# One step of four line recurrences for both batches at once, seeded into PSUM

## What was changed

One step now takes both batches together: the high parts, low parts and states are tiles of both, and a matmul has 2 x 256 columns. PSUM holds four slots of one line each. ScalarE (down, right; two lines ahead) or VectorE (up, left; three lines ahead) writes the incoming line plus bias into a slot, for the way down with the normalisation in the same instruction, and all nine matmuls add to it, with no start flag. ScalarE casts `hi` out of PSUM behind the three high matmuls; VectorE subtracts `hi` from the finished slot, which gives `lo`; GpSimd adds `hi` and `lo` to the state that is stored. TensorE issues the high matmuls of line k + 1 ahead of the low ones of line k. The tiles `rough` and `ps_low` are gone, `hi` has four buffers, `lo` two. `lay` runs two lines later than it did. Semaphores are one for both batches. Below is the core of the diff; most of the removed lines stand in the kernel above, and edits of indices are left out.

```diff
+    LAG = 2
+    ACT_AHEAD = 2
+    DVE_AHEAD = 3
+    HIS, LOS, SLOTS = 4, 2, 4
...
-            return ctx.enter_context(nc.psum_tensor(name, [PP, B, 512], F32))
+            return ctx.enter_context(nc.psum_tensor(name, [PP, SLOTS, B, LP], F32))
...
-        hi = sb("hi", [PP, B, 2, LP + 2], F32R)
-        lo = sb("lo", [PP, B, LP + 2], F32R)
+        hi = sb("hi", [PP, HIS, B, LP + 2], F32R)
+        lo = sb("lo", [PP, LOS, B, LP + 2], F32R)
         ring = sb("ring", [PP, RING, B, LP])
         gn1_scale, gn1_bias = sb("gn1_scale", [PP, B]), sb("gn1_bias", [PP, B])
...
+        ps, gn_ps = psum("scan_ps"), ctx.enter_context(nc.psum_tensor("gn1_ps", [PP, 2, B], F32))
 
         edges_clear, between_clear = sem("edges_clear"), sem("between_clear")
...
+        def high_of(k):
+            return hi[:, k % HIS, :, 1:LP + 1]
+        def low_of(k):
+            return lo[:, k % LOS, :, 1:LP + 1]
+        def arrived(engine, way, g, s, k, kept):
+            if kept and KEPT[way][s]:
+                if way == "up" and s == 1 and k == T - 1:
+                    engine.wait_ge(skipped_in, 16)
+            elif k == 0:
+                engine.wait_ge(loaded[way][s], landed(way, g, s))
+        def slot_free(engine, way, g, k, kept):
+            if not (way == "down" and kept and k < SLOTS):
+                engine.wait_ge(lo_ready, states0(way) + T * g + k - SLOTS + 1)
+        def high_free(engine, way, g, k, first):
+            if not (way == "down" and first and k < HIS):
+                engine.wait_ge(state_done, states0(way) + T * g + k - HIS + 1)
...
+                def slot(k):
+                    return ps[:, k % SLOTS]
+                def high_products(way, g, k):
+                    pe.wait_ge(seeded[way], seeds0(way) + T * g + k + 1)
+                    pe.wait_ge(hi_ready, states0(way) + T * g + k)
+                    for shift in range(3):
+                        last = nc.tensor.matmul(slot(k), w_hi[:, TAPS_OF[way], shift], hi[:, (k - 1) % HIS, :, shift:shift + LP],
+                                                start=False, stop=False, skip_group_check=True)
+                    last.then_inc(conv_done, 1)
+                def low_products(way, g, k):
+                    pe.wait_ge(hi_ready, states0(way) + T * g + k + 1)
+                    for shift in range(3):
+                        nc.tensor.matmul(slot(k), w_lo[:, TAPS_OF[way], shift], hi[:, (k - 1) % HIS, :, shift:shift + LP],
+                                         start=False, stop=False, skip_group_check=True)
+                    pe.wait_ge(lo_ready, states0(way) + T * g + k)
+                    for shift in range(3):
+                        last = nc.tensor.matmul(slot(k), w_hi[:, TAPS_OF[way], shift], lo[:, (k - 1) % LOS, :, shift:shift + LP],
+                                                start=False, stop=shift == 2, skip_group_check=True)
+                    last.then_inc(low_done, 1)
+                def steps(way, g, first=False, last=False):
+                    for k in range(2 * T):
+                        if not (last and k == 2 * T - 1):
+                            high_products(way, g, k + 1)
+                        if not (first and k == 0):
+                            low_products(way, g, k)
...
+                pe.wait_ge(edges_clear, 1)
+                for j in range(SLOTS):
+                    nc.tensor.matmul(slot(j), w_hi[:, 0, 0], hi[:, 0, :, 0:LP], start=True, stop=False, skip_group_check=True
+                                     ).then_inc(slots_set, 1)
...
+                def seed(way, g, s, k, kept=False, bare=False):
+                    arrived(v, way, g, s, k % T, kept)
+                    slot_free(v, way, g - s, k, kept)
+                    to, of = ps[:, k % SLOTS], line(way, s, k % T, kept)
+                    if bare:
+                        ins = nc.vector.tensor_copy(to, of)
+                    else:
+                        ins = nc.vector.tensor_scalar(to, of, b_sb[:, TAPS_OF[way]:TAPS_OF[way] + 1], None, ALU.add)
+                    ins.then_inc(dve_seeded, 1)
+                def steps(way, g, first=False, last=False):
+                    for k in range(2 * T):
+                        done = states0(way) + T * g + k
+                        v.wait_ge(hi_ready, done + 1)
+                        if not (first and k == 0):
+                            v.wait_ge(low_done, convs0(way) + T * g + k)
+                        if not (way == "down" and first and k < LOS):
+                            v.wait_ge(state_done, done - LOS + 1)
+                        nc.vector.tensor_tensor(low_of(k), ps[:, k % SLOTS], high_of(k), ALU.subtract).then_inc(lo_ready, 1)
+                        if way in laid:
+                            ahead = k + DVE_AHEAD
+                            if ahead < 2 * T:
+                                seed(way, g + ahead // T, ahead // T, ahead, first)
+                            elif not last:
+                                seed(way, g + ahead // T, ahead // T - 2, ahead - 2 * T)
+                for way in WAYS:
...
+            @block.gpsimd
+            def _(pool):
                 def room(way, g, s, k, kept):
...
+                def steps(way, g, kept=False):
+                    for k in range(2 * T):
                         s = k // T
...
+                        room(way, g + s, s, k % T, kept)
+                        pool.wait_ge(hi_ready, states0(way) + T * g + k + 1)
+                        pool.wait_ge(lo_ready, states0(way) + T * g + k + 1)
+                        nc.gpsimd.tensor_tensor(state(way, s, k), high_of(k), low_of(k), ALU.add).then_inc(state_done, 1)
...
+                def seed(way, g, s, k, kept=False, bare=False):
+                    arrived(act, way, g, s, k % T, kept)
+                    slot_free(act, way, g - s, k, kept)
+                    to, of = ps[:, k % SLOTS], line(way, s, k % T, kept)
+                    if way == "down":
+                        shift = gn1_bias if bare else down_shift
+                        for b in range(B):
+                            ins = nc.scalar.activation(to[:, b], of[:, b], ACT.Identity, bias=shift[:, b:b + 1], scale=gn1_scale[:, b:b + 1])
+                    elif bare:
+                        ins = nc.scalar.copy(to, of)
+                    else:
+                        ins = nc.scalar.activation(to, of, ACT.Identity, bias=b_sb[:, TAPS_OF[way]:TAPS_OF[way] + 1], scale=1.0)
+                    ins.then_inc(act_seeded, 1)
+                def behind(way, g, k):
+                    at = k - LAG - LEAD - (k - LAG) % LEAD
+                    gone, s = (g + at // T, at // T) if at >= 0 else (g - 1, 1)
+                    for half in range(2):
+                        lay_block(way, gone, s, at % T, 2 * ((k - LAG) % LEAD) + half, 2 * LEAD)
                 def steps(way, g, first=False, last=False):
...
+                        if first and k == 0:
+                            act.wait_ge(seeded[way], seeds0(way) + 1)
+                        else:
+                            act.wait_ge(conv_done, convs0(way) + T * g + k)
+                        high_free(act, way, g, k, first)
+                        nc.scalar.copy(high_of(k), ps[:, k % SLOTS]).then_inc(hi_ready, 1)
+                        if way in laid:
+                            if not (first and k < LEAD + LAG):
+                                behind(way, g, k)
+                        else:
+                            ahead = k + ACT_AHEAD
+                            if ahead < 2 * T:
+                                seed(way, g + ahead // T, ahead // T, ahead, first)
+                            elif not last:
+                                seed(way, g + ahead // T, ahead // T - 2, ahead - 2 * T)
```

More of the change, by code:

```diff
@@ L1172, in scans @@
         off, gm = sb("gn1_off", [PP, B]), sb("gn1_gm", [PP, B])
-        ps, ps_low, gn_ps = psum("scan_ps"), psum("scan_ps_low"), psum("gn1_ps")
+        down_shift = sb("down_shift", [PP, B])
+        ps, gn_ps = psum("scan_ps"), ctx.enter_context(nc.psum_tensor("gn1_ps", [PP, 2, B], F32))
         edges_clear, between_clear = sem("edges_clear"), sem("between_clear")
@@ L1179, in scans @@
             sem("gn1_sum_ready"), sem("gn1_root_ready"), sem("gn1_scale_ready"), sem("gn1_step"))
[L1181 to L1186, removed]
+        slots_set, conv_done, low_done = sem("slots_set"), sem("conv_done"), sem("low_done")
+        hi_ready, state_done, lo_ready = sem("hi_ready"), sem("state_done"), sem("lo_ready")
+        act_seeded, dve_seeded = sem("act_seeded"), sem("dve_seeded")
+        seeded = {"down": act_seeded, "up": dve_seeded, "right": act_seeded, "left": dve_seeded}
         loaded = {way: [sem(f"{way}_loaded{s}") for s in range(2)] for way in WAYS}
@@ L1196, in convs0, with seeds0 @@
             return (W - 1) * WAYS.index(way)
+        def seeds0(way):
+            return W * (WAYS.index(way) // 2)
         def arriving(way, s):
@@ L1208, in landed, with line @@
```

(122 more changed lines are left out.)

1 line of the change is left out of this document (removed).

## What the kernel has to compute

```python
def _conv1d(x, w, b):
    y = jax.lax.conv_general_dilated(x, w, window_strides=(1,), padding=[(2, 2)], ...)
    return y + b[None, :, None]
def step(w, b):
    def f(carry, inp):
        nxt = inp + _conv1d(carry, w, b)
        return (nxt, nxt)
    return f
_, d_rest = jax.lax.scan(step(down_w, down_b), d0, xs[1:])      # down
_, u_rest = jax.lax.scan(step(down_w, down_b), u0, seq)         # up
_, r_rest = jax.lax.scan(step(right_w, right_b), r0, ws[1:])    # right
_, l_rest = jax.lax.scan(step(left_w, left_b), l0, R[Ww - 2::-1])  # left
...
x = x + _L1_conv_ref(_gn(x), ...)
```

## Where the time went without the edit

| | before |
|---|---|
| median of 3 runs | 10238.47 us (10228.02 to 10239.95) |
| span of the profiled execution | 10244.7 us |
| TensorE busy | 9248.3 us (90%) |
| VectorE busy | 7669.6 us (75%) |
| ScalarE busy | 6283.6 us (61%) |
| GpSimd busy | 2991.7 us (29%) |
| TensorE's idle time before the high product | 30.7 us of the span |
| DMA | 2101.31 MB, mean 205 GB/s |

### Profiler output for the unedited kernel

The page is one execution under the profiler, slowest core; times in us unless marked ns, Lnnn a source line. Parts: engine busy times, 40 slices in busy tenths (PEclk is TensorE's granted clock), DMA queues, the critical chain, the costliest instruction groups (busy, mean ns, idle before and its releaser), DMA issues. The chain is left out here.

```text
span 10244.7 us, 212155 instructions
## 1 busy us (share of the span) xinstructions
PE 9248.3 (90%) x72264; PEld 8910.2 (87%) x72264; DVE 7669.6 (75%) x15539; ACT 6283.6 (61%) x11050; POOL 2991.7 (29%) x4335
## 2 busy tenths in 40 slices
PE   3999999999999999999899999999999999999100
PEld 3999999999999997777699999999999999999100
DVE  8888888777777775666677777777899987777323
ACT  3777777777777775444466668999633346666000
POOL 0000000000000000000166666666666666666000
PEclk9999999999999999999899999999999999999555
DMA  8888887666666666999889896777766657777999
GB/s 269 168 170 168 168 170 143 131 129 133 136 131 135 135 131 150 291 278 293 235 191 195 203 195 191 219 210 217 210 205 217 211 184 200 196 203 188 370 433 401
DMA packets 770603, 2101.31 MB, mean 205 GB/s; under 512 B 58976, under 2 KB 633728, under 8 KB 674256
## 3 DMA queue, kind: packets, MB, share of 16 engines
q1 hardware_dynamic: 629824, 1744.21, 66.6%
q0 software_dynamic: 34304, 151.01, 5.7%
q10 hardware_dynamic: 106368, 204.76, 5.6%
HBM read 1344.55 MB, written 754.97 MB: 205 GB/s over the span
## 5 line engine op out<-in xcount | busy, mean ns | idle before, releaser
L1542 ACT CAST hi<-rough 112x256 fp32r<-112x256 f32 x4096 | 1666.2, 407 | 1414.4 <-DVE rough L1455 1362.8
L1375 PE MATMUL scan_ps<-hi,scan_high 112*112 112x256 f32 x12264 | 2122.7, 282 | 30.7 <-ACT hi L1542 30.7
L1455 DVE SCALAR_TENSOR_TENSOR rough<-scan_ps,scan_bias,lines 112x256 f32<-112x256 f32 x4086 | 2136.4, 523 | 18.4 <-issue 14.0
L1386 PE MATMUL scan_ps_low<-lo,scan_high 112*112 112x256 f32 x12264 | 2136.1, 283 | 0.9 <-POOL lo L1487 0.7
L1381 PE MATMUL scan_ps_low<-hi,scan_low 112*112 112x256 f32 x12264 | 2123.9, 282 | 0.0
L463 PE MATMUL conv_ps<-tap_low,x_high 128*128 128x432 f32 (+2 forms) x6144 | 1905.4, 310 | 0.0
L463 PE MATMUL conv_ps<-tap_high,x_low 128*128 128x432 f32 (+2 forms) x6144 | 1904.0, 310 | 0.0
L463 PE MATMUL conv_ps<-tap_high,x_high 128*128 128x432 f32 (+2 forms) x6144 | 1882.0, 306 | 11.7 <-DVE x_edge L659 7.3
L1375 PEld LDWEIGHTS scan_ps<-hi,scan_high 112*112 112x112 f32 x12264 | 1695.0, 176 | 32.0 <-ACT hi L1542 31.5
L1386 PEld LDWEIGHTS scan_ps_low<-lo,scan_high 112*112 112x112 f32 x12264 | 1685.7, 176 | 6.3 <-POOL lo L1487 2.1
L1381 PEld LDWEIGHTS scan_ps_low<-hi,scan_low 112*112 112x112 f32 x12264 | 1684.1, 176 | 0.0
(11 more groups left out here) (142 smaller groups left out, 11625.5 us busy)
## 6 DMA issues: line engine op xcount, KB each, us to landing
raw<-x SPq DMA_DIRECT2D x764, 256.0 KB, 5.0
d_rows<-lines SPq DMA_DIRECT2D x32, 3584.0 KB, 30.4
u_cols<-lines SPq DMA_DIRECT2D x64, 1792.0 KB, 13.3
r_cols<-lines SPq DMA_DIRECT2D x32, 3584.0 KB, 24.3
lines<-u_cols SPq DMA_DIRECT2D x31, 3584.0 KB, 16.5
lines<-r_cols SPq DMA_DIRECT2D x30, 3584.0 KB, 16.6
lines<-d_rows SPq DMA_DIRECT2D x30, 3360.0 KB, 15.7
v_blocks<-xs ACTq DMA_DIRECT2D x128, 768.0 KB, 4.5
```

Of the source, the lines that this page charges most:

```text
L1375: last = nc.tensor.matmul(ps[:, b, 0:LP], high[:, shift], hi[:, b, (k - 1) % 2, shift:shift + LP], start=shift == 0, stop=shift == 2)
L1386: last = nc.tensor.matmul(ps_low[:, b, 0:LP], high[:, shift], lo[:, b, shift:shift + LP], start=False, stop=shift == 2)
L1455: nc.vector.scalar_tensor_tensor(rough[:, b, k % 2], ps[:, b, 0:LP], bias, line(way, s, k % T, b, kept), ALU.add, ALU.add).then_inc(rough_ ...
L1542: nc.scalar.copy(hi[:, b, k % 2, 1:LP + 1], rough[:, b, k % 2]).then_inc(hi_ready[b], 1)
```

## Forecast, written ahead of the run

TensorE was taken as the bound: nine matmuls of 512 columns make a line 2.10 us instead of 2.14, 0.04 us less, some 75 us over 2048 lines, with the rest hidden. Expected 10165 us, between 10095 and 10290.

## Timing with the edit

About level: a run takes 0.48% less time than it did.

The kernel takes 10183.23 us (median of 4 runs, 10182.32 to 10184.16) where it took 10238.56 us beside it: the ratio is 0.9952, with a 95% interval of 0.9939 to 0.9965. That is 55 us less by the medians. The profiled executions differ by a little more, 10182.5 us after against 10244.7 us before.

The account below looks back on a forecast made before the run.

Parts of the forecast that it names:

- TensorE binds where the change acts: Recurrences: TensorE has no idle time in the settled stretch; 18 matmuls of 118.8 ns make a line 2.14 us.
- A column costs 0.45 ns, and hardly anything is fixed: TensorE's matmuls: 0.45 to 0.46 ns a column, read from the convolution; halving their number saves nearly no fixed cost.
- the forecast's own prices: TensorE's matmuls: 118.8 ns for 256 columns, 233 ns extended to 512; a line 2.10 us after.
- The other engines fit below 2.10 us a line: Each line: VectorE's low part 0.85 us, GpSimd's sum 1.38, ScalarE's cast 0.81 at most; up just hidden.
- the bound of 0.81 us: ScalarE's cast of 512 columns: at most 0.81 us, from twice the rows of 256 columns.
- that of the high products: Chain of three high matmuls 0.70 us, drain 0.16, cast 0.8: about 1.8 us with handovers; it fits.
- the 2.12 us that I had as the most: ScalarE in the up way: cast beside two copies of 0.65 us, at most 2.12 us, taken as just hidden.
- The rival of the prediction: PSUM-ScalarE-TensorE handovers do not fit: line 2.25 us in all four ways, about 10460 us; slower by over 0.2% had 0.22.

## Review

### Why the prediction was right, and where it was not

The forecast was 10165 us, faster, between 10095 and 10290. Measured were 10183 us, 55 us less than before, where the forecast had some 75.

**The main cause.** TensorE is the bound of the recurrences before and after, and its time is set by the columns that pass through it, not by the number of matmuls. The change halves the matmuls and keeps the columns. In the settled stretches a matmul of 256 columns costs 118.8 ns, one of 512 costs 234.1 ns, so merging two saves 3.5 ns, nine times a line: 0.031 us, and 64 us over 2048 lines. With the matmuls alone cut back to 256 columns, and all else of the change kept, the kernel took 10245.07 us, 62 us more than with 512 columns and 0.12% above the kernel before. The new structure (seeds in PSUM, one semaphore for both batches, VectorE's line sum gone) therefore brings no gain of its own over the whole kernel. Nor was it the weight loads, one for each matmul, that set the 118.8 ns, though the profile has them busy all the time before: in the convolution, at the same clock, matmuls of 144 columns start 112 ns apart with larger weights (128x128 against 112x112), and matmuls of 96 columns 85 ns apart with weights of 128x96.

**TensorE binds where the change acts.** Right: taking a third of its matmuls away (the products of the low weights) made the kernel 493 us faster. But for one way it was not the whole truth. In the way right VectorE stood close behind TensorE before, which I did not read. The windows of before in down, right and left, and VectorE's two groups in right (count, busy us, mean ns):

```profile
5500.00:6000.00 500.00, 500.00 (x4205) 499.95 (x4204) 395.52 (x934) 342.20 (x701) 322.28 (x468) 1.00 0.89 199
...
7500.00:8000.00 500.00, 500.00 (x4181) 498.88 (x4180) 461.88 (x930) 189.27 (x465) 320.94 (x465) 1.00 0.65 210
8500.00:9000.00 500.00, 499.92 (x4205) 499.05 (x4204) 390.82 (x935) 341.63 (x701) 322.21 (x467) 1.00 0.75 198
```

```profile
L1455 DVE SCALAR_TENSOR_TENSOR rough<-scan_ps,scan_bias,lines 112x256 f32<-112x256 f32 x465 | 303.2, 652 | 1.9 <-issue 1.9
L1460 DVE TENSOR_TENSOR lines<-scan_ps_low,rough 112x256 f32<-112x256 f32 x465 | 197.5, 425 | 36.2 <-DVE rough L1455 1.0
```

Right reads its lines with a stride, and the first operation takes 652 ns there, where it takes 479 in the other ways. VectorE was busy 461.88 of the 500 us, 92%, and TensorE's matmuls stood 119.6 ns apart, not 118.8. This way gained the most, 20.7 us against 12.7 to 16.2 in the others. With the rest of the change kept and the matmuls cut back to 256 columns, VectorE was busy 128.65 of 400 us in right, a matmul took 119.1 ns, and the way 1099.7 us where it took 1104.1 before. So about 4 us of this way's gain come from the new structure and 16 from the size. That VectorE's load was what held TensorE back there is likely but not shown, as the structure changed more than that load.

**A column costs 0.45 ns, and hardly anything is fixed.** Right in kind and a little off in size. From matmuls of 432 and 288 columns of another stage I extended to 233 ns for 512 columns; measured are 234.1 ns. By the forecast's own prices the gain is 9 x (2 x 118.8 - 233) ns, 0.041 us a line or 85 us; I wrote 0.04 us a line, and 75 us for 2048 lines, where the product is 82. By the measured prices it is 0.031 to 0.032 us a line, 64 us. So 1.1 ns in the price of a matmul is 20 us of gain: the difference of two numbers that lie 1.5% apart hangs on their last digit. That the forecast came within 18 us of the time is in part luck, as its slip in the product went the right way. The Trainium skill, page "TensorE: Matmul & The Clock Gate", section "Back-to-back issue gap", gives N/1.2 ns at the lower clock and N/2.4 + 2.5 ns at the higher for isolated matmuls. At the lower clock the trace agrees (three of 512 columns start 1.28 us apart, 427 ns each). At the higher it does not: 118.8 and 234.1 ns were measured, where the formula has 109.2 and 215.8. By it the saving would be an estimated 9 x 2.5 ns a line, 46 us over 2048 lines; the measurement decides.

**The other engines fit below 2.10 us a line.** Right: ScalarE's cast of 512 columns took 587 ns, below the bound of 0.81 us, and VectorE 691 ns, GpSimd 1295 ns. In the way up the cast is finished 0.62 us before it is needed. But the only chain that I added up was that of the high products, about 1.8 us. In down, right and left another one is the tightest: low products, drain, VectorE's subtraction, low products again, 1.86 us by the run with the low weights left out, 0.25 us under TensorE's 2.107. In up that run was held by ScalarE (busy 390.31 of 400 us) at 1.874 us a line, below the 2.12 us that I had as the most for its cast and two copies. The rival of the prediction, handovers that make a line 2.25 us, was 0.39 us from this loop. With the seeds of up and left (the writes of line and bias into PSUM) given to ScalarE it came true in one way: 2.533 us a line in up, and 10393.92 us.

**The turns from one way to the next were left out of the sum.** The forecast put nothing for them, and they gave back 7.7 us. At a turn the pipeline is empty, and the longer work of both batches on one line stands bare. At the turn from up to right, after:

```profile
7272.35 1.01 ACT L1569 COPY scan_ps<-lines 112x512 f32<-112x512 f32 x1 [2.56 <-DMA lines<-lines]
7273.30 1.11 ACT L1571 ACTIVATE scan_ps<-lines,scan_bias 112x512 f32<-112x512 f32 x1
7274.44 0.59 ACT L1588 CAST hi<-scan_ps 112x512 fp32r<-112x512 f32 x1
...
7275.17 1.59 PE L1401 MATMUL scan_ps<-hi,scan_high 112*112 112x512 f32 x3 [12.64 <-ACT hi L1588]
```

and before:

```profile
7299.19 0.37 DVE L1473 COPY rough<-lines 112x256 f32<-112x256 f32 x1 [8.15 <-DMA lines<-lines]
...
7299.60 0.41 ACT L1542 CAST hi<-rough 112x256 fp32r<-112x256 f32 x1 [2.96 <-DVE rough L1473]
...
7300.06 0.98 PE L1375 MATMUL scan_ps<-hi,scan_high 112*112 112x256 f32 x3 [9.47 <-ACT hi L1542]
```

From the landed line to the first matmul 2.8 us pass after (7272.35 to 7275.17), of which two seeds of 1.01 and 1.11 us stand ahead of the first cast; before it was 0.9 us. The rest of the 3.2 us by which this turn grew passes before the line lands. At the turn from down to up the idle time rose from 1.35 to 3.69 us, and the clock fell with it, where it had stayed at 1.00 before. The timeline of TensorE after that turn:

```profile
6180.85 1.18 PE L1401 MATMUL scan_ps<-hi,scan_high 112*112 112x512 f32 x3 [3.69 <-DVE scan_ps L1472]
6182.80 1.59 PE L1401 MATMUL scan_ps<-hi,scan_high 112*112 112x512 f32 x3 [0.77 <-ACT hi L1588]
6184.19 1.48 PE L1409 MATMUL scan_ps<-hi,scan_low 112*112 112x512 f32 x3
6185.47 1.48 PE L1414 MATMUL scan_ps<-lo,scan_high 112*112 112x512 f32 x3
6186.75 1.48 PE L1401 MATMUL scan_ps<-hi,scan_high 112*112 112x512 f32 x3
6188.03 0.93 PE L1409 MATMUL scan_ps<-hi,scan_low 112*112 112x512 f32 x3
```

Groups of three start 1.28 us apart until 6188, which is the lower clock of 1.2 GHz; before, behind 1.35 us of idle time, groups of half as many columns soon started 0.35 us apart. At the turn from right to left the kernel before fell to the lower clock as well, though for half as long, behind an idle time hardly longer:

```profile
8405.63 0.60 PE L1375 MATMUL scan_ps<-hi,scan_high 112*112 112x256 f32 x3 [1.46 <-ACT hi L1542]
...
8407.98 0.84 PE L1381 MATMUL scan_ps_low<-hi,scan_low 112*112 112x256 f32 x3
8408.62 0.84 PE L1386 MATMUL scan_ps_low<-lo,scan_high 112*112 112x256 f32 x3
```

Its groups start 0.64 us apart there until 8411. Up is the way into which the clock fell only after the change, and up gained least, 12.7 us, where left gained 16.2; no run separated the clock from the longer fill.

### What to carry to other kernels

Before matmuls are merged, divide the distance between their starts by the columns at two sizes that the trace already has. If the quotient is nearly the same (0.464 and 0.457 ns a column here), TensorE is paid by the column, and halving the number of instructions buys only the small fixed rest, here 3.5 ns a matmul; the columns themselves would have to go. Work taken off an engine that had room (most of the 1506 us of VectorE here) hardly shows in the time, and where three engines share a line, place each task by the sum in order of its engine: here 2.1 us a line was the budget, and one seed of 0.69 us too many in one way cost 211 us. In a recurrence, look also at what fills the pipeline at each start, as it grows with the size of a step.

### What the runs showed of the hardware

- A column of an fp32r matmul costs exactly a period at the lower clock (427 ns for 512 columns, 213 ns for 256, at 1.2 GHz), but at the granted clock of 1.00, which is 2.4 GHz, 234.1 ns for 512, where 213.3 ns would be a period each. The rest grows with the columns, 12.1 ns at 256 and 20.8 ns at 512, so most of it is no fixed cost of an instruction. What it is stays open; no run here changed the type of the operands or the traffic beside them.
- TensorE can work almost without pause and stay at the lower clock. With each matmul cut into four of 128 columns it was busy 393.35 of 400 us at a granted clock of 0.50, 187 ns a matmul, all through the recurrences, and the kernel took 19688.96 us. This was the largest effect of any run. Why the clock did not rise was not isolated.
- Short matmuls meet a floor that is not their columns: 112 ns for 144 columns with weights of 128x128 at the full clock, 187 ns for 128 columns with weights of 112x112 at half clock. That it is the weight load is likely, not shown.
- An idle time of 3.69 us at a turn was followed by about 7 us at the lower clock. In the kernel before one of 1.35 us was not, and one of 1.46 us at another turn was, for about 3.4 us.
- ScalarE's seed, an addition of the bias from SBUF into PSUM on 112x512, took 0.69 us from contiguous lines (in the run where it seeded the way up) and 1.16 us in the way right, where the line is read with a stride of 16 elements.
